# Cross-attention with experts: the prologue's order on TensorE, and the experts' bias of batch 0 on VectorE

### Which function is being tuned?

```python
x = x + xattn(ctx, layernorm(x))    # q = lat @ Wq; k, v = [ctx_n, lat] @ Wkv; softmax(q k^T / 8) v @ Wout
probs = softmax(x2 @ Wg)            # x2 = layernorm(x)
scores = the two largest of probs, divided by their sum, 0 elsewhere
h = relu((x2 * mask) @ W1[e] + b1[e])
y = h @ W2[e] + b2[e]
out = x + sum over e of scores[e] * y
```

### What was edited?

In the prologue TensorE makes the first maxima unit before the two transposes of the context, the second half of K's projection and the fourth unit before the first half of V's projection, and the sixth unit right behind the fifth. ScalarE copies K's second half before V's first half. The bias product of batch 0, its copy by ScalarE and the waits on them are gone; instead b2 is loaded as eight more rows into `rows`, transposed with the others into `cols`, and added by VectorE in the operation that multiplies by the scores. For the first expert of batch 0 that operation writes the sum directly. The load of the scores of batch 1 waits on `acc_v` in place of `y_scaled`. Batch 1 keeps its bias product.

```diff
--- before.py
+++ after.py
@@ -114,8 +114,8 @@
         x_tok = sb("x_tok", [P, B, QT, D])
         acc = x_tok
         ctx_tok = sb("ctx_tok", [CP, B, CT, D])
-        rows = sb("rows", [E * HC + 4, P])
-        cols = sb("cols", [P, E * HC + 4])
+        rows = sb("rows", [E * HC + 4 + E, P])
+        cols = sb("cols", [P, E * HC + 4 + E])
         ident = sb("ident", [P, P])
         ident_r = sb("ident_r", [P, P], F32R)
         sel = sb("sel", [P, QT])
@@ -197,7 +197,6 @@
         x1_ps = [mx[:, 0, :], o_ps]
         x2_ps = [mx[:, 0, :], o_ps]
         rank_ps = [mx[:, 1, :], o_ps]
-        bias_ps = [pj, o_ps]
         score_ps = [mx[:, 1, :], o_ps]
         turned_ps = [mx[:, 0, :], pj]
         sum_turned = [o_ps, pj]
@@ -352,6 +351,9 @@
                 return o_ps if half else mx[:, 1, :]
             return [mx[:, 0, :], mx[:, 1, :], pj][g % 3]
 
+        def b2_col(e):
+            return cols[:, E * HC + 4 + e:E * HC + 5 + e]
+
         def y_t(b):
             return v_sb[:, b, 2:4, :].rearrange("p k c -> p (k c)")
 
@@ -393,6 +395,7 @@
                 sp.dma_start(x_tok[:, 0, at], x[0].rearrange("(p t) d -> p t d", p=P)[:, at]) \
                   .then_inc(x_half_in[i], 16)
             sp.dma_start(rows[0:E * HC, :], b1.rearrange("e (c p) -> (e c) p", p=P)).then_inc(rows_loaded, 16)
+            sp.dma_start(rows[E * HC + 4:, :], b2).then_inc(rows_loaded, 16)
             sp.dma_start(ctx_tok[:, :, :, :], ctx_in.rearrange("b (p t) d -> p b t d", p=CP)) \
               .then_inc(ctx_loaded, 16)
 
@@ -468,7 +471,7 @@
                 sp.wait_ge(rows_out, 16 * (b + 1))
                 for e in range(E):
                     if b:
-                        sp.wait_ge(y_scaled, e + 1)
+                        sp.wait_ge(acc_v, e + 1)
                     sp.dma_start(spread[:, e, :], score_rows[b, e].partition_broadcast(P)).then_inc(spread_in[e], 16)
             sp.wait_ge(out_ready, 1)
             sp.dma_start(out[0].rearrange("(p t) d -> p t d", p=P), acc[:, 0]).then_inc(stored, 16)
@@ -645,8 +648,8 @@
 
             pe.wait_ge(consts, 1)
             keep_awake(8)
-            pe.wait_ge(rows_loaded, 16 * 5)
-            pe.transpose(o_ps[:, 0:E * HC + 4], rows[:, :], ident[0:E * HC + 4, 0:E * HC + 4]) \
+            pe.wait_ge(rows_loaded, 16 * 6)
+            pe.transpose(o_ps[:, 0:E * HC + 4 + E], rows[:, :], ident[0:E * HC + 4 + E, 0:E * HC + 4 + E]) \
               .then_inc(cols_turned, 1)
             for n in range(QT):
                 mm = turn_inputs(0, n, mx[:, n // 2, n % 2 * P:(n % 2 + 1) * P])
@@ -656,12 +659,12 @@
             project_first(pj, 0, N).then_inc(q_ready, 1)
             pe.wait_ge(cols_ready, 1)
             project_base(o_ps)
+            keep_awake(2)
+            pe.wait_ge(q_hi_done, 1)
+            lead(0, 0, mx)
             for n in range(QT, QT + CT):
                 mm = turn_inputs(0, n, sc[:, 0, 1, (n - QT) * CP:(n - QT + 1) * CP])
             mm.then_inc(norm_turned, 1)
-            keep_awake(2)
-            pe.wait_ge(q_hi_done, 1)
-            lead(0, 0, mx)
             lead(0, 1, sc[:, 1])
             pe.wait_ge(kd_lo_done, 1)
             project_k(0, 0, sc[:, 0, 0, :])
@@ -670,23 +673,23 @@
             project_q(1, pj)
             pe.wait_ge(max_done, 1)
             lead(0, 2, mx)
+            pe.wait_ge(kd_lo_done, 2)
+            pe.wait_ge(base_lo_done, 1)
+            project_k(0, 1, o_ps)
+            pe.wait_ge(max_done, 2)
+            lead(0, 3, sc[:, 1])
             pe.wait_ge(ctx_gained, 1)
             pe.wait_ge(wv0_split, 1)
             pe.wait_ge(k_lo_done, 1)
             project_v(0, 0, sc[:, 0])
-            pe.wait_ge(max_done, 2)
-            lead(0, 3, sc[:, 1])
-            pe.wait_ge(kd_lo_done, 2)
-            pe.wait_ge(base_lo_done, 1)
-            project_k(0, 1, o_ps)
             pe.wait_ge(max_done, 3)
             lead(0, 4, mx)
+            pe.wait_ge(max_done, 4)
+            lead(0, 5, sc[:, 1])
             pe.wait_ge(kv_hi_ready, 3)
             pe.wait_ge(kv_lo_pool, 1)
             pe.wait_ge(v_copied, 1)
             project_v(0, 1, sc[:, 0])
-            pe.wait_ge(max_done, 4)
-            lead(0, 5, sc[:, 1])
             pe.wait_ge(k_lo_done, 2)
             project_k(1, 0, o_ps)
             pe.wait_ge(max_done, 5)
@@ -776,11 +779,9 @@
                     mm = pe.transpose(score_ps[b][0:E, t * P:(t + 1) * P], score[:, b, t, :], ident[:, :])
                 mm.then_inc(score_turned, 1)
 
-            def bias_term(b):
-                pe.wait_ge(score_copied, b + 1)
-                if not b:
-                    pe.wait_ge(sum_copied, STEPS - 1)
-                pe.matmul(bias_ps[b], b2_sb[:, :], score_t[:, b, :], start=True, stop=True).then_inc(bias_ready, 1)
+            def bias_term():
+                pe.wait_ge(score_copied, 2)
+                pe.matmul(o_ps, b2_sb[:, :], score_t[:, 1, :], start=True, stop=True).then_inc(bias_ready, 1)
 
             def layer_one(g):
                 b, e = g // E, g % E
@@ -807,8 +808,6 @@
                 e = g % E
                 if g >= 3:
                     pe.wait_ge(acc_v, g - 2)
-                elif g == 2:
-                    pe.wait_ge(bias_copied, 1)
                 elif g == 1:
                     pe.wait_ge(score_copied, 1)
                 pe.wait_ge(w2_split, min(g + 1, E))
@@ -853,7 +852,7 @@
             def turn_acc(b):
                 pe.wait_ge(acc_v, SCALED if b else E)
                 if not b:
-                    pe.wait_ge(bias_copied, 2)
+                    pe.wait_ge(bias_copied, 1)
                 for t in range(QT):
                     mm = pe.transpose(sum_turned[b][:, t * P:(t + 1) * P], acc_t(b)[:, t * P:(t + 1) * P], ident[:, :])
                 mm.then_inc(acc_turned, 1)
@@ -883,14 +882,12 @@
                 if g == 1:
                     pe.wait_ge(exp_done, STEPS * KT)
                     total(s)
-                if g == 2:
-                    bias_term(0)
                 if g == 6:
                     turn_x2(1)
                 if g == 10:
                     turn_scores(1)
                 if g == 11:
-                    bias_term(1)
+                    bias_term()
                 if LAG <= g < SCALED + LAG:
                     layer_two(g - LAG)
                 if g == 2:
@@ -972,7 +969,7 @@
             act.wait_ge(wqk_loaded[0], 32)
             act.copy(wqk_hi[:, 0, :, :], wqk_raw[:, 0, :, :]).then_inc(wqk0_hi_ready, 1)
             act.wait_ge(cols_turned, 1)
-            act.copy(cols[:, :], o_ps[:, 0:E * HC + 4]).then_inc(cols_ready, 1)
+            act.copy(cols[:, :], o_ps[:, 0:E * HC + 4 + E]).then_inc(cols_ready, 1)
             for i, at in enumerate(X_HALVES):
                 act.wait_ge(kv_ready, i + 1)
                 act.copy(kv_hi[:, 0, at], kv_t[:, 0, at]).then_inc(kv_hi_ready, 1)
@@ -992,8 +989,8 @@
             k_high(0, 0, sc[:, 0, 0, :])
             kd_high(0, slice(KB, KD), 2)
             q_high(1, pj)
+            k_high(0, 1, o_ps)
             copy_v(0, 0, sc[:, 0])
-            k_high(0, 1, o_ps)
             copy_v(0, 1, sc[:, 0])
             k_high(1, 0, o_ps)
             k_high(1, 1, mx[:, 1, :])
@@ -1096,8 +1093,8 @@
                 act.copy(score_t[:, b, :], score_ps[b][0:E, :]).then_inc(score_copied, 1)
 
             def copy_bias(b):
-                act.wait_ge(bias_ready, b + 1)
-                act.copy(acc_t(b), bias_ps[b]).then_inc(bias_copied, 1)
+                act.wait_ge(bias_ready, 1)
+                act.copy(acc_t(b), o_ps).then_inc(bias_copied, 1)
 
             gate_exp_of(0)
             copy_output(STEPS - 1)
@@ -1111,8 +1108,8 @@
                     copy_scores(g // E)
                 if g == 1:
                     copy_sum(STEPS - 1)
-                if g in (1, 11):
-                    copy_bias(g // E)
+                if g == 11:
+                    copy_bias(1)
                 if g == 7:
                     gate_exp_of(1)
             for half in range(2):
@@ -1379,12 +1376,19 @@
                 dve.wait_ge(y_ready, g + 1)
                 dve.wait_ge(spread_in[e], 16 * (b + 1))
                 y = y_ps(g)
-                dve.tensor_tensor(y, y, spread[:, e, :], ALU.mult).then_inc(y_scaled, 1)
-                dve.wait_ge(y_scaled, g + 1)
-                if e == 0:
-                    dve.wait_ge(bias_copied, b + 1)
+                if g == 0:
+                    dve.scalar_tensor_tensor(acc_t(b), y, b2_col(e), spread[:, e, :], ALU.add, ALU.mult) \
+                       .then_inc(acc_v, 1)
+                    return
+                if b == 0:
+                    dve.scalar_tensor_tensor(y, y, b2_col(e), spread[:, e, :], ALU.add, ALU.mult) \
+                       .then_inc(y_scaled, 1)
                 else:
-                    dve.wait_ge(acc_v, g)
+                    dve.tensor_tensor(y, y, spread[:, e, :], ALU.mult).then_inc(y_scaled, 1)
+                dve.wait_ge(y_scaled, g)
+                if g == E:
```

(2 more changed lines are left out.)

### What did one profiled run look like?

One profiled execution on the slowest core, in us unless ns is written; L12 is line 12 of the kernel. 1 busy time (PEld: TensorE's weight loads), 2 busy tenths in 40 slices (PEclk: granted clock), 3 DMA queues, 4 the chain that ended last, 5 costly groups with the idle time before them and its releaser, 6 DMA issues.

```text
span 330.3 us, 6108 instructions
## 1 busy us (share of the span) xinstructions
PE 323.2 (98%) x2221; PEld 217.1 (66%) x2221; DVE 252.7 (77%) x399; ACT 214.3 (65%) x311; POOL 271.0 (82%) x183
## 2 busy tenths in 40 slices
PE   7899999999999999999999999999999999999996
PEld 6676665575848475665657484756694658888785
DVE  6989579988869796979688696969657347589475
ACT  2656587584949484766759494958634765587963
POOL 5649999998978996998888888879798799588763
PEclk9999999999999999999999999999999999999999
DMA  4370000111020211011010101110110117000531
GB/s 142 97 198 0 2 0 16 38 20 32 4 64 4 49 19 34 11 27 34 18 34 18 35 18 36 17 36 2 35 33 4 33 34 233 26 0 0 158 116 50
DMA packets 23714, 14.28 MB, mean 43 GB/s; under 512 B 13571, under 2 KB 18873, under 8 KB 23685
## 3 DMA queue, kind: packets, MB, share of 16 engines
q1 hardware_dynamic: 23389, 13.76, 15.8%
q10 hardware_dynamic: 296, 0.13, 0.1%
HBM read 13.14 MB, written 0.74 MB: 42 GB/s over the span
## 4 chain that ended last, share of the span: by engine, by line
PE 94%; DVE 3%; DMA 1%; issue 0%; ACT 0%; DVEq 0%
PE xo L599 24%; PE sc L575 22%; PE sc L484 6%; PE sc L485 5%; PE sc L486 5%; PE mx L525 3%; PE xo L525 3%; PE sc L585 2%; PE mx L701 2%; PE xo L701 2%; PE sc L599 2%; PE mx L484 2%; PE mx L485 2%; PE mx L486 2%; PE xo L610 1%; PE mx L818 1%
## 5 line engine op out<-in xcount | busy, mean ns | idle before, releaser
L1563 POOL TENSOR_TENSOR psum_acc<-psum_acc,probs 111x1024 f32<-111x1024 f32 x40 | 98.7, 2467 | 5.0
L954 ACT ACTIVATE probs<-sc 111x1024 f32<-111x1024 f32 x94 | 93.6, 1027 | 11.9 <-PE sc L585 7.1
L575 PE MATMUL sc<-q_pair,k_pair 64*111 64x512 f32 x564 | 85.6, 408 | 0.0
L599 PE MATMUL xo<-probs,v_sb 111*64 111x512 f32 x360 | 80.6, 596 | 0.0
L1163 DVE TENSOR_REDUCE part_max<-mx 128x4 f32<-128x888 f32 x48 | 51.6, 1076 | 34.8 <-PE mx L525 34.7
L599 PEld LDWEIGHTS xo<-probs,v_sb 111*64 111x64 f32 x360 | 24.5, 137 | 44.1 <-issue 43.0
L575 PEld LDWEIGHTS sc<-q_pair,k_pair 64*111 64x111 f32 x564 | 42.3, 171 | 14.4 <-issue 3.9
L1563 POOL TENSOR_TENSOR psum_acc<-probs 111x1024 f32<-111x1024 f32 x16 | 38.4, 2397 | 15.5 <-ACT probs L954 15.4
L1163 DVE TENSOR_REDUCE part_max<-xo 128x4 f32<-128x888 f32 x45 | 48.7, 1082 | 0.9
L958 ACT COPY o_t<-xo 128x512 f32<-128x512 f32 x15 | 8.8, 586 | 54.4 <-PE xo L599 54.4
L1570 POOL TENSOR_TENSOR psum_acc<-psum_acc,normed 111x1024 f32<-111x1024 f32 x12 | 28.6, 2382 | 12.7 <-DVE normed L1185 12.7
(11 more groups left out here) (298 smaller groups left out, 655.3 us busy)
## 6 DMA issues: line engine op xcount, KB each, us to landing
spread<-score_rows SPq DMA_DIRECT2D x16, 256.0 KB, 5.1
recips<-recip_rows SPq DMA_DIRECT2D x30, 128.0 KB, 2.9
w_raw<-in_L_ffn_W SPq DMA_DIRECT2D x8, 128.0 KB, 2.2
wv_raw<-in_L_xattn_Wkv SPq DMA_DIRECT2D x4, 128.0 KB, 3.1
wout_sb<-in_L_xattn_Wout SPq DMA_DIRECT2D x1, 512.0 KB
wqk_raw<-in_L_xattn_Wq SPq DMA_DIRECT2D x7, 64.0 KB, 2.0
wqk_raw<-in_L_xattn_Wkv SPq DMA_DIRECT2D x7, 64.0 KB, 2.1
x_tok<-in_x SPq DMA_DIRECT2D x2, 128.0 KB, 2.5
```

Source lines behind the costliest of these rows:

```text
L575: mm = pe.matmul(tile_ps(s, kt)[0:KP, h, :], k_pair[r, s % QKB, k_part, at], q_pair[r, s % QKB, q_part, :], start=(fresh and k_part + q_pa ...
L599: mm = pe.matmul(out_ps(s)[h * HD:(h + 1) * HD, :], v_sb[0:KP, s // 2 % 2, kt, at:at + HD], probs[0:KP, e % RING, h, :], start=(kt == 0), ...
L954: act.activation(probs[0:KP, e % RING, :, :], tile_ps(s, kt)[0:KP, :, :], ACT.Exp).then_inc(exp_done, 1)
L1563: pool.tensor_tensor(psum_acc[0:KP, s % 2, :, :], first, probs[0:KP, e % RING, :, :], ALU.add) \
```

### What were the times without the change?

| what | value |
|---|---|
| median of the runs | 331.49 us |
| the profiled execution | 332.03 us |
| its span in the profile | 330.3 us |
| TensorE busy (PE) | 323.2 us, 98% |
| GpSimd busy (POOL) | 271.0 us, 82% |
| VectorE busy (DVE) | 252.7 us, 77% |
| ScalarE busy (ACT) | 214.3 us, 65% |
| granted TensorE clock, mean | 0.999 |
| the chain that ended last, by engine | PE 94%, DVE 3%, DMA 1% |

### What was expected?

The prediction took TensorE to bound the kernel at both places, the experts of batch 0 and the prologue. It summed 331.49 - 1.25 (experts) - 0.15 (prologue) = 330.1 us, range 329.4 to 331.1.

### What happened to the run time?

Change in run time: -0.48%.

The kernel after takes 330.10 us (median of 9 runs, 329.89 to 331.1), against 331.61 us for the kernel before in the same series (9 runs). The ratio is 0.9952, with a 95% interval of 0.9943 to 0.9961: 1.3 to 1.9 us faster.

The account below looks back on a forecast made before the run.

Parts of the forecast that it names:

- 1.05 us for the bias product: Experts of batch 0: the bias product stands in TensorE's chain of waits, and its removal saves 1.05 us.
- 0.20 us for the matmul behind it: Experts of batch 0: the second layer's first matmul falls from 0.43 to 0.23 us, saving 0.20 us.
- Nothing waits on what moved: Experts of batch 0: nothing else waits on the moved work, so all of the 1.25 us arrives.
- strongest way to the other side: Context 0.41 us late, GpSimd's low part 0.5 us later, prologue wins nothing, experts' 1.25 us given back: 332.4 us.
- The prologue's order: Prologue: the reordering ends waits of 0.53 and 0.58 us, but not all arrives; 0.35 us gained at its end.
- the charge for the b2 transfer: Prologue: one more transfer ahead of the context on the sync queue may delay normalising; 0.2 us charged against the gain.
- predicted net of 0.15 us for the prologue: Prologue: 0.35 us gained by the reordering, less 0.2 us charged for the b2 transfer, leaves 0.15 us.
- starting value of 331.49 us: Whole kernel: the time of 331.49 us from which the prediction subtracted its savings.

### Why was the prediction right, and which step of it missed?

**The main cause.** The kernel is 1.5 us faster (331.61 to 330.10 us), and most of that is TensorE's time at the experts of batch 0. TensorE is the bottleneck there, without a gap in the chain of waits, and one product fewer (the scores of batch 0 with the bias b2) shortens the kernel by what it and its neighbour took. The prediction put that at 1.05 us for the bias product and 0.20 us for the matmul behind it. The profiles show 5.31 us before and 4.06 us after for the stretch around it, from the last attention step's row sums to batch 1's output projection: exactly 1.25 us. The bias change alone made the kernel 1.4 us faster (ratio 0.9957, 0.9944 to 0.9969), and putting only the product back, with its result unread, made the kernel after 1.0 us slower (ratio to the kernel before 0.9983 in place of 0.9952) and 1.23 us longer in that stretch (5.29 us). The two other savings of that change, ScalarE's copy of the bias (0.59 us) and one VectorE operation of 0.69 us, lie off the path and gave nothing that can be seen: the kernel with the product put back, which has neither, and the kernel with the new order of the prologue alone, which has both, take the same 5.29 us there and the same 51.48 us from there to the end, and their ratios (0.9983 and 0.9991) have overlapping intervals. The Trainium skill says in "FP8 and Floating Point Precision", section "TensorE Precision Notes", that a true FP32 product takes four passes through the array. The trace is near that: the removed product, whose operands are plain FP32, took 1.05 us for 512 columns, where the reduced-precision products of 512 columns beside it take 0.23 us each, a factor of 4.5.

**Nothing waits on what moved.** The prediction said that all of the 1.25 us arrives. As part of the strongest way to the other side it named a new wait for normalised outputs ahead of the output projection. That wait did not come: in the profile after, the projection starts at 274.28 us, directly behind the last product of the second layer, and runs its 5.36 us as before.

**The prologue's order.** The prediction put 0.35 us on the new order of TensorE and ScalarE there, less than the waits that it ends (0.53 us on TensorE, 0.58 us at the last maximum), because the context would come later and K's second half would still wait for GpSimd. From the landing of the inputs to the first score product the three profiles with the new order need 16.79 to 16.81 us, the two with the old order 17.12 us: 0.31 to 0.33 us. The reason held in the main, since a new wait of 0.39 us stands ahead of K's second half, released by GpSimd's low part, and one of 0.35 us for the copy of V. ScalarE's scaling of the normalised context by its gain came 0.70 us later, as foreseen (it started at 11.74 us, before at 11.04 us). But that did not delay the low part, which had waited 0.64 us for another operation of ScalarE; in the timelines of GpSimd before and after:

```profile
13.32 0.66 POOL L1486 TENSOR_TENSOR kd<-o_t,kd 128x222 fp32r<-128x222 f32 x1 [0.64 <-ACT kd L937]
```

```profile
13.37 0.66 POOL L1490 TENSOR_TENSOR kd<-o_t,kd 128x222 fp32r<-128x222 f32 x1
```

So the wait of 0.39 us is there because TensorE reaches K's second half sooner (14.08 us, before 15.28 us), and the 0.5 us of delay that the prediction named in its way to the other side did not come.

**The step that missed: the charge for the b2 transfer.** The prediction took 0.2 us off, for a context that lands late behind one transfer more. The charge measured nothing. From the landing of the inputs to the first score product the old order takes 17.12 us both without and with the transfer, and the new order 16.79 us without it and 16.81 us with it. The context's transfer was issued 0.40 us later, at 2.57 us and not at 2.17 us, but in the profile after VectorE's statistics of the context still started directly behind the work before them, at 5.58 us.

In the profile of the kernel after with the product put back the inputs landed as early as before the change (3.13 us), and there the statistics started 0.10 us later, at 5.57 us and not at 5.47 us. Whether the context's landing held them is not shown. The normalising of the tokens behind them still ended at 6.89 us; VectorE's timeline before, and with the product put back:

```profile
5.89 1.00 DVE L1142 TENSOR_SCALAR normed<-x_tok,moments,rstd 128x128 f32<-128x128 f32 x2
```

```profile
5.57 0.48 DVE L1226 BATCH_NORM_STATS2 stats<-ctx_tok 77x6 f32<-77x128 f32 x2
5.97 0.92 DVE L1143 TENSOR_SCALAR normed<-x_tok,moments,rstd 128x128 f32<-128x128 f32 x2
```

There was slack behind the statistics, and the delay went into it. What sets the end of that normalising is not shown. The predicted net of 0.15 us for the prologue is therefore too small; with the new order alone, the kernel was 0.3 us faster (ratio 0.9991, 0.9982 to 0.9999).

**Why the sum still came out.** With what the stretches show, the sum is 1.25 + 0.32 = 1.57 us, where 1.40 us was predicted and the medians of the two kernels differ by 1.51 us. The missed step is smaller than the spread of single runs (329.89 to 331.1 us for the kernel after). That the predicted 330.1 us and the measured 330.10 us agree so closely is luck: the starting value of 331.49 us was 0.12 us below the 331.61 us that the kernel before took in the longer series, and the charge of 0.2 us was wrong to the other side. The profile after shows the prologue's gain poorly: TensorE enters the attention steps 0.20 us sooner, and 0.11 us are left at the end of them. That could be read as a gain absorbed on the way. The profiles of the new order alone and of the kernel with the product put back have 0.31 and 0.46 us left there, so as far as these profiles show it is spread and not absorption.

### What carries over to other kernels?

Where one engine fills the chain of waits, price what leaves it by its own row and by the row behind it, which can shrink as well; work that moves to an engine off that chain can cost nothing: here VectorE's operations grew from 0.69 to 0.75 us, and nothing of that was seen in the time. A reordering is worth less than the waits that it ends, since others take their place (waits of 0.53 us and 0.58 us ended here, about 0.32 us arrived), so look for the next wait behind each. And before a later transfer is charged, look for the slack at its reader and behind it: only what goes beyond that can cost time. Here a transfer issued 0.40 us later cost nothing.

### What did the runs show of the hardware that was not expected?

VectorE's operation with three inputs takes 0.75 us on 128x512 on an operand in the accumulators, where the two-input multiplication that it replaces takes 0.69 us; the timelines of the kernel before and of the kernel after:

```profile
291.32 0.69 DVE L1382 TENSOR_TENSOR xo<-xo,spread 128x512 f32<-128x512 f32 x1
```

```profile
289.93 0.75 DVE L1384 SCALAR_TENSOR_TENSOR xo<-xo,cols,spread 128x512 f32<-128x512 f32 x1
```

The tail of the kernel can hang on transfers although TensorE is busy there. In the kernel before, the kernel after and the bias change alone, VectorE's scaling ahead of the last experts waits for the scores of batch 1, which go out to memory and come back spread over the partitions; ScalarE's relu and GpSimd's low parts follow it. With the new order of the prologue alone, and with the bias product put back into the kernel after, it is TensorE that ends this wait; VectorE's timelines before and with the new order alone:

```profile
316.17 1.42 DVE L1374 SCALAR_TENSOR_TENSOR sc<-sc,cols,spread 128x512 f32<-128x512 f32 x2 [2.02 <-DMA spread<-score_rows]
```

```profile
315.28 1.42 DVE L1374 SCALAR_TENSOR_TENSOR sc<-sc,cols,spread 128x512 f32<-128x512 f32 x2 [1.57 <-PE sc L486]
```

The start of GpSimd's first low part behind that wait, in the timelines of the kernel before, the kernel after and the bias change alone:

```profile
318.37 1.30 POOL L1541 TENSOR_TENSOR relu_lo<-relu_ring,relu_hi 128x512 fp32r<-128x512 f32 x1 [2.66 <-ACT relu_hi L1077]
```

```profile
316.71 1.30 POOL L1545 TENSOR_TENSOR relu_lo<-relu_ring,relu_hi 128x512 fp32r<-128x512 f32 x1 [2.38 <-ACT relu_hi L1074]
```

```profile
316.38 1.30 POOL L1545 TENSOR_TENSOR relu_lo<-relu_ring,relu_hi 128x512 fp32r<-128x512 f32 x1 [1.96 <-ACT relu_hi L1074]
```

Counted from the start of the output projection, that is 42.73, 42.43 and 42.01 us, and from there to the end of the chain the kernels take 51.96, 51.66 and 51.47 us. The profiles of the new order alone and of the product put back have 42.18 and 42.20 us, with 51.48 us to the end. In these five profiles, then, the end is later by about as much as this start lies beyond 42.2 us. By that comparison 0.5 us of the tail before is such a wait and 0.2 us of the tail after; the 0.3 us between them, out of the 1.7 us between the two spans, is no effect of the change as far as these profiles show. What makes the scores' way through memory longer in one execution than in another was not tried.
